# Moving two group normalisations of GpSimd within the first pass of a convolution-style attention kernel

**Profiler page.** How to read it: one execution, slowest core, us unless ns; L and a number is a source line. 1 busy time by engine, 2 the same in 40 slices (tenths; PEclk the granted TensorE clock), 3 DMA queues, 4 the chain that set the end, 5 groups by cost and what they waited for, 6 DMA issues and landing times.

```text
span 371.5 us, 10006 instructions; the slowest of 8 cores (369.5 to 371.5 us)
## 1 busy us (share of the span) xinstructions
PE 331.6 (89%) x3975; PEld 219.2 (59%) x3975; DVE 309.4 (83%) x700; ACT 295.0 (79%) x591; POOL 246.2 (66%) x281
## 2 busy tenths in 40 slices
PE   2502797999899999999999999999999999999994
PEld 2401453444355455555455554558999999999992
DVE  0789887899488899889888898867889889889895
ACT  1125767997799899999999997443999999999994
POOL 2224436499678887888878887650466766766893
PEclk9955598999899999999999999999999999999999
DMA  7999995235233243334322334539489999999746
GB/s 200 319 334 343 336 317 170 27 112 111 57 84 93 76 103 93 93 103 77 101 92 89 93 97 89 125 103 240 156 262 318 280 301 296 308 300 266 307 175 236
DMA packets 24238, 67.65 MB, mean 182 GB/s; under 512 B 2144, under 2 KB 10592, under 8 KB 22656
## 3 DMA queue, kind: packets, MB, share of 16 engines
q1 hardware_dynamic: 23728, 66.50, 59.6%
q10 hardware_dynamic: 416, 0.39, 0.3%
q0 software_dynamic: 48, 0.13, 0.1%
HBM read 50.10 MB, written 16.90 MB: 180 GB/s over the span
## 4 chain that ended last, share of the span: by engine, by line
PE 71%; DMA 15%; POOL 6%; DVE 4%; issue 1%; ACT 1%; SPq 1%; DVEq 0%; POOLq 0%
DMA x_image<-x_dram 15%; PE ps L1329 12%; PE ps L1330 12%; PE ps L1333 12%; PE ps L1419 7%; PE ps L1401 7%; PE ps L1399 7%; PE ps L1400 7%; PE ps L1367 4%; POOL kv L1166 3%; POOL x_image L1154 1%; PE ps L1298 1%; POOL u L1187 1%; DVE ssum L637 1%; POOL x_image L1150 1%
## 5 line engine op out<-in xcount | busy, mean ns | idle before, releaser
L1329 PE MATMUL ps<-wkv_hi,x_image 128*128 128x496 f16 x250 | 94.6, 378 | 0.9 <-POOL x_image L1150 0.9
L1330 PE MATMUL ps<-wkv_lo,x_image 128*128 128x496 f16 x250 | 94.6, 378 | 0.0
L1333 PE MATMUL ps<-wkv_hi,x_image 128*128 128x496 f16 x250 | 94.3, 377 | 0.0
L611 DVE TENSOR_TENSOR kv<-ps,kvtab 128x992 f32<-128x992 f32 x60 | 70.9, 1183 | 20.3 <-PE ps L1333 20.0
L937 ACT ACTIVATE sq<-kv 128x992 f32<-128x992 f32 x63 | 64.8, 1030 | 11.9 <-DVE kv L611 11.1
L637 DVE TENSOR_REDUCE ssum<-sq 128x32 f32<-128x992 f32 (+1 forms) x63 | 71.1, 1128 | 0.1
L1166 POOL TENSOR_TENSOR kv<-kv,factor 128x512 f32<-128x512 f32 x63 | 66.0, 1048 | 4.9
L1401 PE MATMUL ps<-sq,x_image 128*128 128x256 f16 x252 | 68.7, 273 | 0.0
L1400 PE MATMUL ps<-sq,x_image 128*128 128x256 f16 x252 | 68.7, 273 | 0.0
L1399 PE MATMUL ps<-sq,x_image 128*128 128x256 f16 x252 | 68.7, 273 | 0.0
L1172 POOL TENSOR_TENSOR x_image<-x_image,kv 128x1024 f32<-128x1024 f32 x21 | 49.5, 2359 | 20.6 <-ACT kv L1046 20.2
(11 more groups left out here) (177 smaller groups left out, 501.5 us busy)
## 6 DMA issues: line engine op xcount, KB each, us to landing
x_image<-x_dram SPq DMA_DIRECT2D x24, 1024.0 KB, 9.6
kvtab<-vrow_dram SPq DMA_DIRECT2D x61, 248.0 KB, 3.3
y_dram<-x_image SPq DMA_DIRECT2D x10, 1024.0 KB, 5.6
x_image<-x_dram SPq DMA_DIRECT2D x7, 512.0 KB, 19.6
kvtab<-x_dram SPq DMA_DIRECT2D x4, 512.0 KB, 3.8
y_dram<-kvtab SPq DMA_DIRECT2D x4, 512.0 KB, 5.1
kv<-x_dram SPq DMA_DIRECT2D x3, 512.0 KB, 8.1
y_dram<-kv SPq DMA_DIRECT2D x3, 512.0 KB, 5.9
```

The costliest lines, as they stand in the source:

```text
L611: dve.tensor_tensor(halves_of(kept_places(kv[q][:])), halves_of(heads(kv_ps[p % KVPS])), added, ALU.add).then_inc(kv_evac, 1)
L1329: pe.matmul(out, hi(c, g)[:, px], wkv_hi[:, c, :], start=c == (p in FRONT), stop=False)
L1330: pe.matmul(out, hi(c, g)[:, px], wkv_lo[:, c, :], start=False, stop=False)
L1333: return pe.matmul(out, lo(c, g)[:, px], wkv_hi[:, c, :], start=False, stop=c == CH - 1)
```

**Old kernel.**

| what | value |
|---|---|
| time, median of 3 | 374.1 us (373.37 to 393.43) |
| the profiled execution's own time | 373.26 us |
| its span, slowest core (7) | 371.5 us |
| spans of cores 0 to 7 | 370.9, 371.4, 370.7, 369.9, 371.3, 370.6, 369.5, 371.5 us |
| mean granted clock, cores 0 to 7 | 0.954, 0.954, 0.957, 0.963, 0.949, 0.953, 0.958, 0.949 |
| busy, TensorE | 331.6 us (89%) |
| busy, VectorE | 309.4 us (83%) |
| busy, ScalarE | 295.0 us (79%) |
| busy, GpSimd | 246.2 us (66%) |
| chain that ended last | TensorE 71%, DMA 15%, GpSimd 6%, VectorE 4% |

**Computes.**

```python
x = x + conv(_gn(x))          # _gn: group norm, 32 groups of 8 channels
# conv, for xs of n = 16384 pixels x 256 channels, 8 heads of 32:
q = proj(xs + pos, Wq, bq)
k = _ln(proj(xs + pos, Wk, bk), gK, bK)      # layer norm over a head's 32
v = _ln(proj(xs, Wv, bv), gV, bV)
scores = einsum('bhnd,bhne->bhde', k, v) / n
out = einsum('bhnd,bhde->bhne', q, scores)
out = _ln(out + out, g_ln, b_ln)             # over 256 channels
```

**Change tried.** GpSimd's normalisation of group 9 moves from behind pair 1's scaling to ahead of pair 0's. That of group 10 moves from behind pair 3 as a whole to two tiles behind pair 1 and two tiles behind pair 3. The low part of group 9 moves from behind pair 3 to behind pair 5, that of group 10 from behind pair 5 to behind pair 7. No instruction is added or dropped; ScalarE's program is as before.

```diff
+POOL_STEPS = {0: (9, (0, 1, 2, 3)), 1: (10, (0, 1)), 2: (10, (2, 3))}
...
-            def early_normalise(g):
+            def early_normalise(g, tiles=range(GTILES)):
 
                 if g >= U0R:
 
                     pool.wait_ge(lo0_early, g - U0R + 1)
                 pool.wait_ge(gn_dve, CHAIN + 1)
-                for t in range(GTILES):
+                for t in tiles:
                     row, px = g * GTILES + t, slice(t * W, (t + 1) * W)
                     ins = pool.tensor_scalar(u0[g % U0R][:, px], xr[:, 0, g, px], grstd[:, 0:1], rowshift[:, row:row + 1],
                                              ALU.mult, ALU.add)
-                ins.then_inc(u0_pool, 1)
+                if GTILES - 1 in tiles:
+                    ins.then_inc(u0_pool, 1)
...
                 if late_group(g) is not None:
                     late_low(late_group(g))
-                if 2 <= g < EARLY - BEFORE_SECOND + 2:
-                    early_low(BEFORE_SECOND + g - 2)
-                if 1 <= g < EARLY - BEFORE_SECOND + 1:
-                    early_normalise(BEFORE_SECOND + g - 1)
+                if 3 <= g < EARLY - BEFORE_SECOND + 3:
+                    early_low(BEFORE_SECOND + g - 3)
+                if g in POOL_STEPS:
+                    early_normalise(*POOL_STEPS[g])
```

**Estimate beforehand.** TensorE sets the pace, interrupted by GpSimd: 2.6 us of waits less 0.2 gain 2.4 us, 4.1 where the clock fell. Slowest span 368.3 against 371.5, time down 3.2 to 4 us: 370.5 us, range 369.0 to 372.8.

**After the run.** Run time went down by 1.0%.

The changed kernel took 369.59 and 370.22 us where the kernel before took 373.37, 373.62 and 374.10 us: a ratio of 0.990, 95% interval 0.987 to 0.993, about 3.8 us less.

A forecast was written before the change was run, and what follows sets the result against it.

The forecast's parts named there:

- TensorE sets the pace, so a wait removed in the first pass moves the end: First pass: TensorE runs nearly back to back behind GpSimd's waits, 2.6 us for pairs 3, 6 and 7.
- Group 9's normalisation fits into GpSimd's idle time ahead of the first scaling: GpSimd idles 2.30 us for VectorE there, so 1.73 us fit free; with one low part 2.89 us go ahead of pair 7.
- time for pair 7's factor: GpSimd's own order gives about 90.9 us, VectorE's inverse ends at 90.71; pair 7 ready near 92.2 instead of 94.6.
- Some 0.2 us of wait stay: TensorE's waits for pairs 3, 6 and 7: of 2.6 us some 0.2 stay, 2.4 us gained on every core.
- when TensorE asks for them: Pair 7's outer products: with pairs 3 and 6 no longer waited for, TensorE asks at 94.63 - 2.6 = 92.0 us.
- No fall of the clock with the long wait gone: Behind pair 7's wait: no fall to 1.2 GHz, which cost 1.7 us; cores with it gain 4.1 us, others 2.4.
- The slowest core is core 2 with 368.3 us: Whole span: core 2, without a fall, becomes slowest at 370.7 - 2.4 = 368.3 us against 371.5.
- A fuller ScalarE backlog costs it back: Strongest way to slower: earlier TensorE idles elsewhere, one core takes two slow stretches, 3.4 us, for 375 us; 0.01 slower by over 2%.

**Why the prediction was right.**

Main cause: TensorE's outer products no longer wait for GpSimd's scalings of pairs 3, 6 and 7. The waits fell from 2.6 to 0.44 us on every core, which made the first pass 172.6 - 170.2 = 2.4 us shorter where the clock held; and behind the shorter wait the clock of TensorE no longer falls to 1.2 GHz, which had cost another 1.7 us (174.3 against 172.6 us) on five of eight cores, the slowest among them. On the slowest cores of the two profiles the three stages add up: 73.9 + 174.3 + 123.3 = 371.5 us before, 74.1 + 170.5 + 123.2 = 367.8 us after.

Point by point:

- *TensorE sets the pace, so a wait removed in the first pass moves the end.* It did: with four other orders of GpSimd's work the first pass became shorter with the sum of the waits. With waits of 2.6, 2.0, 1.6, 1.1 and 0.44 us it took 172.6, 171.9, 171.5, 170.8 and 170.2 us where the clock held.
- *Group 9's normalisation fits into GpSimd's idle time ahead of the first scaling, so 1.73 + 1.16 = 2.89 us are gone ahead of pair 7's.* It did fit, with 0.57 us to spare on the slowest core. But a sum of removed work is not a gain. Group 9's part moved alone gained 0.7 of its 1.73 us, as GpSimd then waited 1.02 us for VectorE's inverse of pair 2; the low parts moved alone gained 1.1 of 1.16 us; and the split of group 10, which removes no work, gained the last 0.6 us: with group 10 in one piece TensorE waited 1.11 us. The forecast gave no price to that split. Its time for pair 7's factor didn't come from the sum, however, but from GpSimd's order of work, and it held: 17.0 us behind the first factor were forecast, 16.9 measured.
- *Some 0.2 us of wait stay.* Mis-sized: 0.44 to 0.46 us stayed. The outer products of pair 7 were forecast to start 18.3 us behind the first factor, and did (92.34 - 74.08). What was off is when TensorE asks for them: 18.1 us were forecast, from the recorded waits of 2.6 us, and it was 17.8 (92.34 - 0.46 - 74.08). A wait costs more than its record: pairs 4 to 6 took 92.67 - 91.23 = 1.44 us with a recorded wait of 0.21 us and 1.05 us without one, 0.18 us more than the record; for pairs 2 and 3 it was 1.31 against 0.76 us with a recorded 0.40, 0.15 us more. So TensorE comes 0.3 us earlier for pair 7 and waits that much longer. That 2.4 us were forecast and 2.4 measured is partly luck: too small a rest of wait and too small a price of the waits that went cancel.
- *No fall of the clock with the long wait gone.* Shown from two sides. Behind waits of 1.96 us 11 of 22 cores fell, with the longest wait at 1.24 us or less none of 20; and in the kernel before with this wait filled by eight matmuls (1.85 us) none of eight fell, each at the 172.6 or 173.2 us of an unfallen core. The Trainium skill ("TensorE: Matmul & The Clock Gate", Part 1: The HAM clock gate) says that the clock gate has two levels, 1.2 and 2.4 GHz, and is set by how busy TensorE has been; these runs agree, with falls behind 1.96 us of idle time and none where it was filled.
- *The slowest core is core 2 with 368.3 us.* It was core 6 with 367.8 us, and core 2 had 366.9 us. The start of the first pass differs by up to 1.8 us from core to core (72.3 to 74.1 us after) and the order of the cores isn't kept from one execution to the next. That the sum came within 0.5 us is luck of this kind: a start at 74 us was there in both, on another core.
- *A fuller ScalarE backlog costs it back.* It didn't: TensorE waited for nothing else behind pair 7 up to 180 us.

The share of the clock in the time over many executions is known only roughly. Between the kernels before and after, the mean span of the cores fell by 370.4 - 367.1 = 3.3 us (uncertainty 0.5); the waits make 2.4 of it, which leaves 0.9 us for the clock, and the falls seen in the profiles, 1.7 us on 9 of 16 cores, make 1.0. In the same way 0.8 us are left with the low parts alone moved and 0.5 us with group 10 in one piece, and filling the wait, which removes the falls and leaves GpSimd's work as it was, gave 0.5 us (uncertainty 0.4).

**What to carry to other kernels.**

Work on a side engine is free only in the gaps where it waits for something else, and a piece larger than the gap is worth cutting. Here 1.73 us taken away ahead of a wait for VectorE gained 0.7 us, 1.16 us taken from where GpSimd had no gap gained 1.1 us, and cutting another 1.73 us in two, each half in front of such a wait, gained 0.6 us with no work removed. Before summing the work removed ahead of a deadline, walk the engine's order step by step against the times at which its inputs are ready. Where a wait of TensorE is followed by a halved clock on some cores, those gain the wait and the slow stretch: here 2.4 + 1.7 us in the first pass, where the others gain 2.4.

**What the runs showed of the hardware.**

- One and the same wait of 1.96 us, to a hundredth of a microsecond on every core, was followed by a fall of TensorE's clock on 11 of 22 cores and by none on the others. The Trainium skill ("TensorE: Matmul & The Clock Gate", Part 1: The HAM clock gate) says that the watch on TensorE's activity runs freely and isn't reset when a kernel starts; that would let equal waits end differently, and no run here shows it. Behind the wait the chain of the kernel before (core 7) shows both levels, matmuls 0.41 us apart at 1.2 GHz and 0.21 us at 2.4 GHz:

```profile
96.56 0.41 PE ps L1333
96.97 0.41 PE ps L1329
...
101.69 0.21 PE ps L1333
```

- A break in a row of outer products costs more than the idle time that is recorded. In one piece 32, 64 and 96 of them took 0.46, 0.76 and 1.05 us, so 0.30 us for each 32 and 0.16 us once; broken by a wait they paid the recorded wait and another 0.15 to 0.18 us.

- On a few cores of every kernel TensorE stands still for 0.3 to 0.9 us ahead of one outer product of the first pass, for nothing that the profile shows ("issue"), as here on core 0 of the kernel with the low parts alone moved; such cores had 0.2 to 1.0 us more than their neighbours in the first pass. The cause stays open.

```profile
PE ps L1367 <- POOL kv L1166: 2.0, 3, 1.2
PE ps L1367 <- issue: 0.7, 1, 0.7
```
